# Products of constants between the real ones of TensorE, and earlier gate products, in a four-layer kernel

## What was changed

Three things are done. The helper `stay_busy` moves out, and takes a PSUM bank. Groups of its products (128x128 by 128x256, bf16) are put into TensorE's stream: 10 ahead of each chunk's decay matrix and of each chunk's output products in the third layer, and 40 at each of four places, ahead of the transpose in the gates, ahead of and behind the fourth layer's logits, and behind its ranks. Some waits change their order around them. The gate products of chunks 0, 1 and 2 are issued after expert tiles 36, 38 and 46, no longer after the last tile.

```diff
--- before.py
+++ after.py
@@ -290,6 +290,8 @@
         W_FROM = 6
         DVE_HIDDEN = FIRST + 11
         FILLERS, FIRST_FILLERS = 4, 24
+        MIX_FILLERS, GAP_FILLERS = 10, 40
+        GATES_AT = (36, 38, 46)
         LOAD_FROM = 37
         wh = wh_all[:, :, 0:2 * P]
         SHARED_TILES = HT - E0 * HID0 // P
@@ -794,6 +796,11 @@
                 if LOAD_FROM <= n < LOAD_FROM + QUADS:
                     load_experts(n - LOAD_FROM)
 
+        def stay_busy(pe, bank, products):
+            ones_and_zeros = ident[:, :].bitcast(BF16)
+            for _ in range(products):
+                pe.matmul(ps[:, bank, 0:2 * P], ones_and_zeros[:, 0:P], ones_and_zeros, start=True, stop=True)
+
         def fused_pe(pe):
             free = [(A.xnT_ready, 0)]
 
@@ -956,12 +963,6 @@
                 pe.matmul(ps[0:GR, 4 + c, :], gk_ctx[:, :], ctxT[:, chunk_cols(c)], start=True, stop=False)
                 pe.matmul(ps[0:GR, 4 + c, :], w["gk_q"][:, :], xnT_all[:, chunk_cols(c)], start=False,
                           stop=True).then_inc(gates_ps, 1)
-
-            ones_and_zeros = ident[:, :].bitcast(BF16)
-
-            def stay_busy(products):
-                for _ in range(products):
-                    pe.matmul(ps[:, DOWN, 0:2 * P], ones_and_zeros[:, 0:P], ones_and_zeros, start=True, stop=True)
 
             def attend(c, q):
                 j, i = divmod(q, 3)
@@ -1000,23 +1001,22 @@
                     turn_y(c)
                 if t == 3:
                     ln_turn(C, c)
-                if n == STEPS + 1:
-                    for c in range(CHUNKS - 1):
-                        gate_products(c)
+                if n in GATES_AT:
+                    gate_products(GATES_AT.index(n))
 
             def step(s, n):
                 attend(*divmod(s, SLOTS))
                 if n < 0:
-                    stay_busy(FILLERS)
+                    stay_busy(pe, DOWN, FILLERS)
                 if 0 <= n < EXPERT_TILES:
                     up_and_gate(n)
                 if DOWN_LAG <= n < EXPERT_TILES + DOWN_LAG:
                     down(n - DOWN_LAG)
                 finish(s, n)
 
-            stay_busy(FIRST_FILLERS)
+            stay_busy(pe, DOWN, FIRST_FILLERS)
             ln_turn(A, 0)
-            stay_busy(FIRST_FILLERS)
+            stay_busy(pe, DOWN, FIRST_FILLERS)
             loaded_for(pe, "proj")
             project(0)
             ln_turn(A, 1)
@@ -1074,6 +1074,7 @@
             pool.wait_ge(slot_consts, 1)
 
         def gates_pe(pe):
+            stay_busy(pe, UP, GAP_FILLERS)
             pe.wait_ge(row_ready, 1)
             pe.transpose(ps[0:S, 0, 0:P], en_r[:, :], ident[:, :]).then_inc(en_turned, 1)
 
@@ -1192,8 +1193,9 @@
         def mlstm_pe(pe):
             def log_d(c):
 
+                pe.wait_ge(dmat_taken, c + 1)
+                stay_busy(pe, 4, MIX_FILLERS)
                 pe.wait_ge(by_key_ready, c + 1)
-                pe.wait_ge(dmat_taken, c + 1)
                 for j in range(TPC):
                     o = ps[:, 4 + j // 2, (j % 2) * NH * S:(j % 2 + 1) * NH * S]
                     pe.matmul(o, by_key[:, j * P:(j + 1) * P],
@@ -1214,9 +1216,10 @@
                 last.then_inc(qk_ps, 1)
 
             def outputs(c):
+                pe.wait_ge(h_read, c + 1)
+                stay_busy(pe, 6, MIX_FILLERS)
                 pe.wait_ge(vext_ready, c * 2 + 2)
                 pe.wait_ge(cmat_ready, c + 2)
-                pe.wait_ge(h_read, c + 1)
                 for j in range(TPC):
                     for h in range(NH):
                         for b2 in range(2):
@@ -1547,7 +1550,10 @@
             s = s1
             loaded_for(pe, "ffn1")
             loaded_for(pe, "experts1")
+            pe.wait_ge(dmat_taken, CHUNKS + 1)
+            stay_busy(pe, 4, GAP_FILLERS)
             logits_pe(pe, s, Dl, E1, w["gwT1"][:, :])
+            stay_busy(pe, 4, GAP_FILLERS)
             pe.wait_ge(slot_consts, 1)
             pe.wait_ge(mask_ready, 1)
 
```

## The computation

```python
x = x + _L0_xattn_ref(_layernorm(x), ctx, ctx, ...)
x = x + _L0_ffn_ref(_layernorm(x), ...)
x = x + _L1_xattn_ref(_layernorm(x), ctx, ctx, ...)
x = x + _L1_ffn_ref(_layernorm(x), ...)

# third layer, _L1_xattn_ref, per sequence and head
ig, fg = concat([q, k, v]) @ igate_kernel + igate_bias, ... @ fgate_kernel + fgate_bias
cs = cumsum(log_sigmoid(fg))
log_D = where(ltr, cs - cs.T, -inf) + ig.T
max_log_D = max(log_D, axis=-1)
C = (qh @ kh.T / sqrt(32)) * exp(log_D - max_log_D)
normalizer = maximum(abs(sum(C, axis=-1)), exp(-max_log_D))
h = (C / (normalizer + EPS)) @ vh
# then each head is normalised and scaled

# fourth layer, _L1_ffn_ref
probs = softmax(x @ gate_weight.T); topw, topi = top_k(probs, 8)
# each expert gathers its tokens: h = silu(x @ gate) * (x @ up); out = h @ down; weighted and summed
```

## Baseline

| | us |
|---|---|
| median of 3 runs | 521.22 |
| lowest, highest | 521.09, 523.27 |
| the profiled execution's own time | 520.15 |
| its span in the profile | 517.4 |

### One profiled run, no edit

How to read it: one execution, slowest core, us unless ns; L and a number is a source line. 1 busy time by engine, 2 the same in 40 slices (tenths; PEclk the granted TensorE clock), 3 DMA queues, 4 the chain that set the end, 5 groups by cost and what they waited for, 6 DMA issues and landing times.

```text
span 517.4 us, 7329 instructions
## 1 busy us (share of the span) xinstructions
PE 344.4 (67%) x2618; PEld 232.9 (45%) x2618; DVE 275.6 (53%) x746; ACT 180.0 (35%) x317; POOL 199.4 (39%) x208
## 2 busy tenths in 40 slices
PE   5899998989879998898984587650812273444300
PEld 4566656555556555554631254350702163434200
DVE  8465866587486866787861124658586020101204
ACT  1456555665656655443532322200100030000000
POOL 4953323333213424201007002334000777888770
PEclk9999999999999999999998555555556585666755
DMA  6860021112111122368512000000201223333337
GB/s 193 321 219 2 1 84 43 47 56 46 39 64 40 41 65 47 84 236 235 170 29 86 6 1 1 0 2 0 81 1 22 62 50 47 46 49 46 30 35 243
DMA packets 28448, 37.13 MB, mean 72 GB/s; under 512 B 7798, under 2 KB 17366, under 8 KB 28156
## 3 DMA queue, kind: packets, MB, share of 16 engines
q1 hardware_dynamic: 20544, 29.77, 19.0%
q0 software_dynamic: 6144, 4.72, 6.3%
q10 hardware_dynamic: 1728, 2.23, 1.3%
HBM read 29.74 MB, written 6.84 MB: 71 GB/s over the span
## 4 chain that ended last, share of the span: by engine, by line
PE 21%; POOL 14%; DVE 12%; issue 6%; DMA 5%; ACT 2%; SPq 0%; ACTq 0%; DVEq 0%; POOLq 0%
POOL sums L1397 8%; POOL slots L1387 5%; PE ps L1199 4%; PE ps L941 3%; PE ps L1224 2%; PE ps L913 1%; PE ps L914 1%; PE ps L1050 1%; PE ps L915 1%; DMA sums_in<-sums 1%; PE ps L1202 1%; PE ps L1587 1%; DMA slots<-slot_rows,slot_row 1%; DVE hT L561 1%; DMA slot_rows<-gsel 1%
## 5 line engine op out<-in xcount | busy, mean ns | idle before, releaser
L417 POOL TENSOR_TENSOR hT<-hact,hbuf 128x512 f32<-128x512 f32 x32 | 42.2, 1319 | 102.1 <-ACT hact L684 90.4
L691 ACT ACTIVATE up_a<-ps,b_sb 128x512 f32<-128x512 f32 x52 | 35.8, 688 | 85.5 <-PE ps L915 85.5
L941 PE MATMUL ps<-hT,wexp_sb 128*128 128x512 f32 x104 | 55.3, 613 | 8.8 <-DVE hT L561 5.4
L913 PE MATMUL ps<-xh,wh 128*128 128x512 f32 x104 | 50.9, 489 | 2.3 <-DVE zbuf L551 2.3
L551 DVE SCALAR_TENSOR_TENSOR zbuf<-ps,b_sb,up_a 128x512 f32<-128x512 f32 x52 | 38.8, 747 | 25.3 <-ACT up_a L691 25.1
L1387 POOL DMA_INDIRECT slots<-slot_rows,slot_row x32 | 31.0, 968 | 43.3 <-issue 43.3
L1499 DVE TENSOR_TENSOR zbuf<-hact,ps 96x512 f32<-96x512 f32 x8 | 5.5, 684 | 71.8 <-PE ps L1587 71.8
L914 PE MATMUL ps<-xl,wh 128*128 128x512 f32 x104 | 41.2, 396 | 0.0
L915 PE MATMUL ps<-xh,wl 128*128 128x512 f32 x104 | 41.0, 394 | 0.0
L1578 PE MATMUL ps<-ident_sb,slots 128*128 128x128 f32 x32 | 8.0, 398 | 46.8 <-DMA slots<-slot_rows,slot_row 46.8
L367 POOL TENSOR_TENSOR ln_rstd<-ln_var,minus_half 128x4 f32<-128x4 f32 x12 | 13.1, 1094 | 56.8 <-DVE ln_var L362 56.7
(11 more groups left out here) (206 smaller groups left out, 763.8 us busy)
## 6 DMA issues: line engine op xcount, KB each, us to landing
wexp_sb<-in_wexp SPq DMA_DIRECT2D x8, 640.0 KB, 7.1
spread<-rw_rows SPq DMA_DIRECT2D x16, 256.0 KB, 3.4
wexp_sb<-in_wexp SPq DMA_DIRECT2D x1, 2496.0 KB, 10.4
sums<-zeros SPq DMA_DIRECT2D x2, 1088.0 KB, 6.4
spread<-rw_rows SPq DMA_DIRECT2D x8, 224.0 KB, 3.1
wl_raw<-in_wexp SPq DMA_DIRECT2D x1, 1664.0 KB, 7.4
spread<-rw_rows SPq DMA_DIRECT2D x8, 192.0 KB, 4.2
spread<-rw_rows SPq DMA_DIRECT2D x8, 160.0 KB, 3.5
```

The lines of the kernel that those rows point to most:

```text
L417: pool.tensor_tensor(hT[:, n % 2, :], hact[:, n % 2, :], hbuf[:, n % 2, :], ALU.mult).then_inc(h_ready, 1)
L691: act.activation(up_a[:, n % 2, :], ps[:, UP, :], ACT.Identity, bias=w["b1"][:, k:k + 1]).then_inc(up_ready, 1)
L913: pe.matmul(o, high, xh[:, cols], start=True, stop=False, skip_group_check=True)
L941: pe.matmul(ps[:, DOWN, :], w["wexp0"][:, k, 2 * P:3 * P], hT[:, n % 2, :], start=first, stop=final, skip_group_check=True).then_inc(h_use ...
```

## Measured

The kernel now needs 2.1% more time.

The changed kernel takes 531.97 us (median of 4 runs, 530.95 to 537.31) against 521.73 us before (4 runs, 521.09 to 523.27): 1.0213 times as long by the means of the runs (1.0196 by the medians), 95% interval 1.014 to 1.0285. The profiled execution took 531.45 us, with a span of 529.6 us against 517.4.

A forecast was written before the change was run, and what follows sets the result against it. It took the bound to be the third layer's TensorE-VectorE round trip at TensorE's lower clock, 1.2 GHz. Terms: -6.5 + 2 - 0.7 - 0.5 = -5.7 us, so 515.5 us, range 508 to 526.

The forecast's parts named there:

- the clock would be up for half of the third layer and give 6.5 us, net of the fillers: Third layer: TensorE's clock expected to fall again as it stands still each round, so half the gain counted, 6.5 us.
- full gain of 13 us: Third layer, fully warm: three rounds give 3.4 us each and the first decay matrix 2.9 us, about 13 us.
- the ten ahead of the decay matrix fall into idle time: Third layer: ten fillers ahead of the decay matrix, estimated 1.2 us, 2.4 at half clock, fall into TensorE's idle time.
- the three early gate products cost 2 us, because TensorE has idle time at tiles 36 and 38: Expert tiles: 1.7 us a chunk, some idle time at tiles 36 and 38, none at 46; 2 us lost.
- 0.7 us come back at the end: Behind the last expert tile: the last transposes no longer wait behind the moved gate products, giving back about 0.7 us.
- the fillers in the fourth layer gain 0.5 us: Fourth layer: the fillers lie in idle time and gain 0.5 us.
- The counter-argument: Third layer stays at 1.2 GHz: output fillers cost 3 x 2.4 us, gate products 2 more, about 530 us; slower 0.25.

## Looking back

### Why the prediction was wrong

The forecast was 515.5 us, faster by 6; the kernel took 531.97 us, slower by 10.2. The main cause is in two halves that were run apart: moving the three chunks' gate products in among the expert tiles costs 6.5 us by itself (528.34 us against 521.80), and the filler products by themselves cost 5.9 us (527.67 us). Most of the fillers' loss is due to the groups of ten ahead of the output products: without those the fillers' kernel took 519.89 us, and the third layer 72.66 us in place of 77.40. The two halves add up to 12.4 us, not 10.2; runs of one kernel lie up to some 7 us apart, so the split is better read from the traces, stretch by stretch: 5.2 us more in the third layer, 5.0 us in the expert tiles, 1.2 us from there to the last gate product.

- **Step: the clock would be up for half of the third layer and give 6.5 us, net of the fillers.** This failed. The trace shows the layer 5.2 us longer. Four groups of ten stand on the path: 1.7 us ahead of the second chunk's decay matrix, and three times 2.13 us ahead of output products, 8.1 us in all. The risen clock returned 2.9 us of it: 0.7 and 1.1 us in two decay matrices, 1.0 us in the third chunk's output products, 0.1 us behind them. The clock was up in two stretches of 4.1 and 3.9 us in which TensorE was busy for 1.84 and 1.71 us only, and in a third of 3.8 us around the end of the third chunk's outputs: it rose behind the fillers and fell before the work was through. The step was also wrong in its own arithmetic. It took half of the full gain of 13 us, as if a round at the low clock cost nothing, but in such a round the fillers ahead of the outputs are a loss, which the prediction itself put at 2.4 us.
- **Step: the ten ahead of the decay matrix fall into idle time.** Right in the later rounds, where 2.2 us of idle time remained behind them; wrong for the second chunk, where the scores are followed at once by the next decay matrix (0.52 us of idle time before) and the fillers put in 2.31 us.
- **Step: the three early gate products cost 2 us, because TensorE has idle time at tiles 36 and 38.** A term sized at 40% of what it was: from the last attention chunk's output projection to the transposes behind the last expert tile it took 65.15 us in place of 60.13, so 5.0 us of the 5.2 that three pairs of 1.72 us amount to. The two pairs at tiles 36 and 38 cost 3.0 us, where the forecast left about 0.3 (2 us less a full 1.7 for the pair at tile 46). The idle time was not room. TensorE stands still ahead of a tile's down product, waiting for VectorE, and VectorE's work needs, by way of ScalarE's copy, products of the tile that stand behind the inserted pair. With the pair in, ScalarE waited 2.76 us for TensorE (0.82 before) and VectorE 1.55 us for ScalarE (no wait before), so the whole circle came later, and the idle time ahead of the next down product but one was still 0.79 us, after 0.88 us before. That the pairs cost this much is measured; the circle as the reason is read from these waits, and no run put the pairs anywhere else.
- **Step: 0.7 us come back at the end.** Right in its mechanism: with the gate products moved and 40 fillers put into the place that they left, the stretch from the transposes behind the last expert tile to the end of the last gate product shrank from 9.11 to 8.44 us. But the forecast left out what the empty place does: TensorE stood still for 4.54 us, its clock went from 1.00 to 0.50, and the last transposes and gate products ran at half speed. With the gate products moved and no fillers the stretch was 10.63 us, so the fall cost 2.2 us and turned the gain into a loss of 1.5 (1.2 in the changed kernel).
- **Step: the fillers in the fourth layer gain 0.5 us.** They gained next to nothing: 34.34 us against 34.27 from its first transposes to its last place products. The ranks became 0.2 us shorter at the higher clock. The 64 products that pick places took 3.6 us in place of 3.3, wholly at the lower clock, but that is not the fillers' doing: the kernel with the gate products moved and no fillers also took 3.60 us for them, and 34.49 us for the stretch.
- **The counter-argument came close, in part by luck.** It said that if the clock stays at 1.2 GHz in the third layer, the fillers ahead of the outputs cost three times 2.4 us and the gate products 2 us more, about 530 us. It names both causes. But its condition did not hold, since the risen clock returned 2.9 us, and it lacks the 1.7 us ahead of the second chunk's decay matrix, 3 us of the gate products' cost and the fall of the clock at the end; these errors partly cancel. Evidence for it was in the profile before: TensorE had been busy 9.35 of 10 us at a clock of 0.50, so a dense stretch of this layer had not raised the clock there, and nothing showed that a burst of 2 us would keep it up for the 12 us behind it.

The Trainium skill, on the page "TensorE: Matmul & The Clock Gate", section "What's actually happening", says that the low clock is the default and that activity releases it. This case agrees in one direction: standing still for 4.54 us ended at 0.50. In the other, the measurement sets a limit: in the changed kernel TensorE was busy 15.09 of 15.09 us from the start of the first decay matrix to the end of the second, and all of it was at 0.50.

### What to carry to other kernels

Idle time of an engine that works in order is room only if what ends it does not itself wait for that engine; otherwise an insertion ahead of it is paid for nearly in full, as 5.0 of 5.2 us were here. Products that are there to raise a clock belong only in gaps that end on another engine's work. A group of them on the path must first earn its own price, here 2.13 us for each of three groups and 1.7 us for a fourth, against 2.9 us returned by all. And where a gain is expected in half of the rounds, the other half has to stand in the sum with its loss. Moving work out of a place also empties the place: look at what the engine's clock does in the gap that is left, here 2.2 us.

### What the runs showed of the hardware

A dense stream of products did not always raise TensorE's clock, and the clock also fell while TensorE was busy all the time. With thirty constant products ahead of each decay matrix, and none ahead of the output products, the clock rose at 294.8 and fell again at 298.2 without any idle time; a second time it rose at 305.0 and fell at 308.5. Both times it had risen in the constant products and fell in the decay matrix, most of whose products have 6 rows. One round later in the same run it stayed up for 14.0 us, through a decay matrix, the output products (2.06 us, 3.63 at the lower clock), the scores and the next fillers, and fell in the following decay matrix, ahead of which TensorE had stood still for 1.25 us. So a decay matrix of the same shape ran at the higher clock to its end in one round and lost it in two others. Whether the shape of the products or the moment at which the clock rose makes the difference is not shown; neither was tried.

The stretch of unchanged code ahead of the gate products differed between profiled executions: the output projection of the last attention chunk began at 208.76 to 212.67 us in seven traces, one of each kernel. Differences of a few us between two traces were therefore read from stretches between the same instructions, not from absolute times.
